# Attention: softmax sums inverted as ten columns on 125 partitions by way of DRAM, the multiply on GpSimd, and a residual write that is not waited for

**Profile.** The page is one execution under the profiler, slowest core; times in us unless marked ns, Lnnn a source line. Parts: engine busy times, 40 slices in busy tenths (PEclk is TensorE's granted clock), DMA queues, the critical chain, the costliest instruction groups (busy, mean ns, idle before and its releaser), DMA issues. The chain is left out here.

```text
span 3991.4 us, 43842 instructions
## 1 busy us (share of the span) xinstructions
PE 2938.3 (74%) x13239; PEld 2075.3 (52%) x13240; DVE 1734.2 (43%) x3263; ACT 992.4 (25%) x2149; POOL 645.2 (16%) x375
## 2 busy tenths in 40 slices
PE   5888649966888872998578588956865578887735
PEld 3555526545766742665264366644634456766523
DVE  6677651134677622333524511031132357666323
ACT  1222320103665620111201211110111245665100
POOL 0000000000554512111100000000010024555032
PEclk9999869987998875999788799968977788898766
DMA  6000360210000014886420300005321100000154
GB/s 240 0 0 0 71 204 1 50 47 8 6 5 3 0 29 146 289 297 210 117 105 2 84 0 11 0 25 169 99 76 32 50 11 3 5 3 0 26 166 130
DMA packets 129057, 271.56 MB, mean 68 GB/s; under 512 B 40666, under 2 KB 41898, under 8 KB 127667
## 3 DMA queue, kind: packets, MB, share of 16 engines
q1 hardware_dynamic: 52723, 132.58, 11.2%
q10 hardware_dynamic: 46848, 92.38, 7.0%
q0 software_dynamic: 29376, 45.16, 3.8%
HBM read 190.83 MB, written 79.14 MB: 68 GB/s over the span
## 5 line engine op out<-in xcount | busy, mean ns | idle before, releaser
L947 POOL TENSOR_TENSOR probs_lo<-x,probs_hi 125x1250 fp32r<-125x1250 f32 x160 | 460.1, 2878 | 1692.9 <-ACT x L919 1498.3
L1001 DVE TENSOR_REDUCE mx<-ps 125x1 f32<-125x500 f32 (+1 forms) x480 | 271.0, 587 | 128.1 <-PE ps L792 115.0
L917 ACT ACTIVATE probs_hi<-ps 125x500 fp32r<-125x500 f32 (+1 forms) x480 | 254.0, 529 | 248.0 <-PE ps L801 245.3
L243 PE MATMUL ps<-onehot_src,onehot_dst 125*128 x1200 | 259.4, 355 | 42.0 <-DVE onehot_dst L219 15.2
L218 DVE TENSOR_SCALAR onehot_src<-iota,src_f 125x1250 f16 x400 | 218.0, 545 | 114.1 <-PE ps L243 101.8
L792 PE MATMUL ps<-K_hi_lo,Q_hi_twice 128*125 128x500 f32 (+1 forms) x480 | 198.9, 421 | 83.4 <-DVE mx L1001 74.7
L919 ACT ACTIVATE x<-ps 125x500 f32<-125x500 f32 (+1 forms) x480 | 255.9, 533 | 0.0
L1488 DVE COPY yb<-ps 78x512 f32<-78x512 f32 (+1 forms) x100 | 68.3, 688 | 357.3 <-PE ps L1423 253.6
L1423 PE MATMUL ps<-w2s,hT 128*78 128x512 f32 (+1 forms) x480 | 220.4, 606 | 3.2 <-ACT hT L1448 3.2
L800 PE MATMUL ps<-Q_hi_twice,K_hi_lo 128*125 128x500 f32 (+1 forms) x480 | 197.2, 411 | 33.6 <-DVE Q_hi_twice L980 15.3
L243 PEld LDWEIGHTS ps<-onehot_src,onehot_dst 125*128 x1200 | 121.5, 102 | 173.6 <-issue 119.3
(11 more groups left out here) (351 smaller groups left out, 5391.8 us busy)
## 6 DMA issues: line engine op xcount, KB each, us to landing
room<-in_L_ffn_w_p ACTq DMA_DIRECT2D x72, 512.0 KB, 5.5
w2s<-in_L_ffn_w ACTq DMA_DIRECT2D x72, 512.0 KB, 6.7
buf<-zeros SPq DMA_DIRECT2D x37, 512.0 KB
slabs<-ah_spill SPq DMA_DIRECT2D x20, 585.9 KB
xb<-buf SPq DMA_DIRECT2D x64, 156.0 KB
yb<-yb POOLq DMA_DIRECT2D x64, 156.0 KB, 7.0
xb<-buf SPq DMA_DIRECT2D x36, 250.0 KB
tv<-in_L_ffn_tv_W_p SPq DMA_DIRECT2D x2, 4096.0 KB
```

Of the source, the lines that this page charges most:

```text
L243: mm_ = pe.matmul(ps[:, 3 * half + c, 0:cn], ohd[:, slot, :].rearrange("p o n -> p (o n)"), ohs[:, slot, c0:c0 + cn].rearrange("p o n -> p ...
L917: act.activation(PH[:, t % 2, c0:c0 + cn], ps[0:P, ST + n, 0:cn], ACT.Exp, scale=SCALE).then_inc(p_hi, 1)
L947: pool.tensor_tensor(PL[:, t % 2, :], PT[:, t % 2, :], PH[:, t % 2, :].bitcast(fp32), ALU.subtract)\
L1001: v.tensor_reduce(mx[:, t, n:n + 1], ps[0:P, SQ + cc % 2, 0:cn], AX.X, ALU.max)\
```

**Old kernel.**

- time, median of three (us): 3995.57
- the profiled execution's own time (us): 3993.08
- its span (us): 3991.4
- mean granted TensorE clock: 0.842
- busy: PE, DVE, ACT, POOL (us): 2938.3, 1734.2, 992.4, 645.2
- maxima, L1001, x480 (us busy): 271.0
- remainders, L947, x160 (us busy): 460.1
- reciprocals, L1015, x80 (ns each): 1709 to 1712
- small DMA write to DRAM, then the read that waits for it: issued at (us): 24.3, 25.5

**Reference program.**

```python
def _L0_ffn_ref(x, ...):                     # x: 1 x 1250 x 512; L3_ffn adds biases
    x1 = layernorm(x, ln1_g, ln1_b)
    ...
    scores = jnp.einsum('bqhd,bkhd->bhqk', q, k) * dh ** (-0.5)
    p = jax.nn.softmax(scores, axis=-1)
    attn_out = jnp.einsum('bhqk,bkhd->bqhd', p, v).reshape(B, S, H) @ wo
    x = x + attn_out
    ...
```

**Change tried.** The sums of a head (one row of 1250) go from the copy in SBUF to DRAM, come back as 125 partitions by ten columns, are inverted there by one instruction of VectorE, go to DRAM again and come back spread over 64 partitions. SyncE issues these transfers, with waits between them. GpSimd multiplies the head's result by the inverse in two pieces (600 and 650 columns), after the fifth remainder of the next head. The residual's write gets a semaphore of its own, on which ScalarE and SyncE wait at the start of attention, no longer the first block. Therefore the weight wo (and its bias), which lies in x's place, is loaded during attention, no longer in the second block.

```diff
-def loads_beside(block, sem, pairs):
+def loads_beside(block, sem, pairs, later=()):
     if pairs:
         @block.sync
         def _(sp):
+            for dst, src, done in later:
+                sp.dma_start(dst, src).then_inc(done, 16)
             for dst, src in pairs:
                 sp.dma_start(dst, src).then_inc(sem, 16)
             sp.wait_ge(sem, 16 * len(pairs))
...
+        sums = sb("sums", [P, 2, T])
+        INV = ((0, 600, room(DH, (600,))), (600, N - 600, sb("inv", [DH, N - 600])[:, :]))
...
+                def turn_sums(h):
+                    sp.wait_ge(ctx_out, h * 3 + 4)
+                    sp.dma_start(sums_dram[0:1, :], cu[DH:DH + 1, :]).then_inc(sums_in, 16)
+                    sp.wait_ge(sums_in, h * 32 + 16)
+                    sp.dma_start(sums[:, 0, :], sums_dram[0, :].rearrange("(p q) -> p q", p=P)).then_inc(sums_in, 16)
+                    sp.wait_ge(inv_ready, h + 1)
+                    sp.dma_start(sums_dram[1, :].rearrange("(p q) -> p q", p=P), sums[:, 1, :]).then_inc(inv_in, 16)
+                    sp.wait_ge(inv_in, h * 48 + 16)
+                    for c0, cn, inv in INV:
+                        sp.dma_start(inv[:, :], sums_dram[1, c0:c0 + cn].partition_broadcast(DH)).then_inc(inv_in, 16)
+
                 load_weights(0, 1)
-                with sp.Fori(1, H) as h:
-                    load_weights(h, h + 1)
+                sp.wait_ge(spare_free, 32)
+                for dst, src in late_loads:
+                    sp.dma_start(dst, src).then_inc(late_in, 16)
+                load_weights(1, 2)
+                load_weights(2, 3)
+                with sp.Fori(0, H - 3) as h:
+                    load_weights(h + 3, h + 4)
+                    turn_sums(h)
+                with sp.Fori(H - 3, H) as h:
+                    turn_sums(h)
+                sp.wait_ge(late_in, 16 * len(late_loads))
...
                 def between(h, j, chunk, has_next, has_second):
-                    act.wait_ge(norm_out, h * HALF + 1)
+                    act.wait_ge(norm_out, h * 2 + 2)
...
+                act.wait_ge(spare_free, 32)
...
-                with pool.Fori(0, H) as h:
-                    for t in range(T):
+                def normalise(h, j, chunk, so_far):
+                    pool.wait_ge(p_lo, so_far)
+                    pool.wait_ge(inv_in, h * 48 + 48)
+                    pool.sem_inc(cu_ready, 1)
+                    for c0, cn, inv in INV:
+                        pool.tensor_tensor(ctxT[DH * j:DH * j + DH, chunk, c0:c0 + cn].rearrange("p o n -> p (o n)"),
+                                           cu[0:DH, c0:c0 + cn], inv[:, :], ALU.mult).then_inc(norm_out, 1)
+                    pool.wait_ge(norm_out, h * 2 + 4)
+
+                last = []
+
+                def tiles(h, j, those, has_next, has_second):
+                    for t in those:
                         remainder(h, t)
+                        if last and t == HALF - 1:
+                            normalise(*last[0], h * T + (HALF + 2))
+
+                def between(h, j, chunk, has_next, has_second):
+                    last[:] = [(h, j, chunk)]
+
+                schedule(pool, tiles, between)
+                normalise(*last[0], H * T + 2)
...
-                def finish(h, j, chunk, m):
-
-                    if m == 0:
-                        v.wait_ge(ctx_out, h * 3 + 4)
-                    c0 = PIECE * m
-                    v.reciprocal(inv[:, m % 2, :], cu[DH:128, c0:c0 + PIECE]).then_inc(inv_ready, 1)
-                    v.wait_ge(inv_ready, h * HALF + (m + 1))
-                    v.tensor_tensor(ctxT[DH * j:DH * j + DH, chunk, c0:c0 + PIECE].rearrange("p o n -> p (o n)"),
-                                    cu[0:DH, c0:c0 + PIECE], inv[:, m % 2, :], ALU.mult).then_inc(norm_out, 1)
+                def invert(h):
+
+                    v.wait_ge(sums_in, h * 32 + 32)
+                    v.reciprocal(sums[:, 1, :], sums[:, 0, :]).then_inc(inv_ready, 1)
...
-                        if last and t < HALF:
-                            finish(*last[0], t)
+                        if last and t == 2:
+                            invert(*last[0])
...
-                for m in range(HALF):
-                    finish(*last[0], m)
+                invert(*last[0])
...
+        x_out = ctx.enter_context(k.semaphore(nc, k.name("x_out")))
...
-        norm_rows(nc, k, x, res, have_stats=True, beside=in_two(rowtiles(x_spill), x) + [(g1[:, :], a[pre + "ln1_g_c"]), (b1[:, :], a[pre + "ln1_b_c"]),
+        norm_rows(nc, k, x, res, have_stats=True, later=[(to, what, x_out) for to, what in in_two(rowtiles(x_spill), x)],
+                  beside=[(g1[:, :], a[pre + "ln1_g_c"]), (b1[:, :], a[pre + "ln1_b_c"]),
...
-                          beside=[(wv, kchunks(a[pre + "wv"])), (wo[:, :, :], kchunks(a[pre + "wo"]))]
+                          beside=[(wv, kchunks(a[pre + "wv"]))]
```

More of the change, by code:

```diff
@@ L347, in in_two, with norm_rows @@
     return [(dst[0:120], src[0:120]), (dst[120:P], src[120:P])]
-def norm_rows(nc, k, x, xn, xT=None, affine=None, eps=1e-5, beside=(), have_stats=False):
+def norm_rows(nc, k, x, xn, xT=None, affine=None, eps=1e-5, beside=(), have_stats=False, later=()):
     with ExitStack() as ctx:
@@ L369, in norm_rows @@
         with nc.Block() as block:
-            loads_beside(block, loaded, beside)
+            loads_beside(block, loaded, beside, later)
             @block.vector
@@ L679, in values, with attention @@
         rows_product(nc, k, terms, None, copy_rows(V))
-def attention(nc, k, x1, w_qk, b_qk, Vall, ctxT, room, spare):
+def attention(nc, k, x1, w_qk, b_qk, Vall, ctxT, room, spare, spare_free, late_loads, sums_dram):
     H, DH = 8, 64
-    HALF, PIECE = 5, 250
+    HALF = 5
     SCALE = DH ** -0.5
@@ L716, in attention @@
         cu = room(128, (N,))
-        inv = room(DH, (2, PIECE))
+        sums = sb("sums", [P, 2, T])
+        INV = ((0, 600, room(DH, (600,))), (600, N - 600, sb("inv", [DH, N - 600])[:, :]))
         mx, mr, negm = sb("mx", [P, T, 3]), sb("mr", [P, T]), sb("negm", [P, T + 1], f32r)
@@ L723, in attention @@
         negm_ready, inv_ready, norm_out = (sem(n) for n in ("negm_ready", "inv_ready", "norm_out"))
+        sums_in, inv_in, late_in, cu_ready = (sem(n) for n in ("sums_in", "inv_in", "late_in", "cu_ready"))
         max_steps, p_hi, p_lo, lo_done = sem("max_steps"), sem("p_hi"), sem("p_lo"), sem("lo_done")
@@ L942, in _ @@
                 pool.sem_inc(p_lo, 2)
+                pool.sem_inc(norm_out, 2)
                 def remainder(h, t):
@@ L956, in _ @@
                 v.sem_inc(w_split, 1)
-                v.sem_inc(norm_out, 1)
                 v.memset(K2[DH:DH + 1, :, :].bitcast(fp32), 1.0).then_inc(ones_set, 1)
@@ L1037, in between @@
                         take_projections(h + 2, j)
-                    last[:] = [(h, j, chunk)]
+                    last[:] = [(h,)]
                 take_v(0)
@@ L1556, with __init__ @@
 class Room:
-    def __init__(self, tile):
-        self.flat, self.used = tile[:, :, :].rearrange("p a b -> p (a b)"), 0
+    def __init__(self, tile, used=0):
+        self.flat, self.used = tile[:, :, :].rearrange("p a b -> p (a b)"), used
     def __call__(self, partitions, shape):
@@ L1618, in add_relu, with transformer @@
     return {"vector": lambda v, i, psum: v.scalar_tensor_tensor(x[:, i, :], psum, 0.0, x[:, i, :], ALU.max, ALU.add)}
-def transformer(nc, k, a, x128, pre, E_, F, cap, func, keep_last, buf, ybuf, x_spill, out=None):
+def transformer(nc, k, a, x128, pre, E_, F, cap, func, keep_last, buf, ybuf, x_spill, sums_dram, out=None):
     with ExitStack() as ctx:
@@ L1639, in transformer @@
             spare = Room(x128)
-            wo, bo, biased = spare(128, (C, D)), spare(P, (1, D))[:, 0, :], sb(c2, "biased", [P, 2, D])
+            wo, bo = spare(128, (C, D)), spare(P, (1, D))[:, 0, :]
+            biased = Room(x128, spare.used)(P, (2, D))
             with ExitStack() as c3:
@@ L1643, in transformer @@
                 norm_rows(nc, k, res, xn, ctxT, (g1, b1),
-                          beside=[(wv, kchunks(a[pre + "wv"])), (wo[:, :, :], kchunks(a[pre + "wo"]))]
-                          + ([(bv[:, 0, :], row(a[pre + "bv"])), (bo[:, :], a[pre + "bo"].partition_broadcast(P))]
-                             if bias else []))
+                          beside=[(wv, kchunks(a[pre + "wv"]))]
+                          + ([(bv[:, 0, :], row(a[pre + "bv"]))] if bias else []))
             split(nc, k, [(ctxT, *pair)])
             values(nc, k, pair, wv, bv, Vplace[0:P])
-            attention(nc, k, pair, a[pre + "wqk"], a[pre + "bqk"] if bias else None, Vplace[0:P], ctxT, room, spare)
+            attention(nc, k, pair, a[pre + "wqk"], a[pre + "bqk"] if bias else None, Vplace[0:P], ctxT, room, spare, x_out,
+                      [(wo[:, :, :], kchunks(a[pre + "wo"]))]
+                      + ([(bo[:, :], a[pre + "bo"].partition_broadcast(P))] if bias else []), sums_dram)
```

(6 more changed lines are left out.)

**After the run.** The edit saved 2.3% of the run time.

The changed kernel takes 3901.06 us (median of four, 3896.91 to 3906.15) against 3992.57 us for the kernel before on the same chip: 91.5 us less, ratio 0.9774 with a 95% interval of 0.9754 to 0.9794.

What follows compares the result with a forecast made beforehand. VectorE was taken to set the pace in a head's first half. Per layer 6 x (9.5 - 2) - 4 = 41 us, two layers 82 us, plus 1 us for the write: predicted 3913 us, range 3885 to 3952.

Steps and rivals of the forecast that it cites:

- The main cause: First half of a head: VectorE sets the pace, inversions start 5.5 us apart, TensorE waits for the maxima; 10.7 us lost.
- 9.5 us off: Heads with predecessor and successor: removing inversion and multiply from VectorE takes about 9.5 us off each.
- The multiply's stall: GpSimd between fifth and sixth remainder: multiply adds some 3 us where it idles 0.56; 2 us stall a head kept.
- Last head and tail: End of each layer: GpSimd limits the last head (+3 us); tail swaps 10.9 us on VectorE for transfers and multiply (+1).
- By way of DRAM: Four small transfers a head, about 1.5 us each, have until the head's fifth remainder, so they hide.
- The residual's write: First block of a layer: not awaiting the write gives 1 us; awaited small loads stand behind its 2.4 MB.
- six heads: Heads of a layer with both a predecessor and a successor; each gains 9.5 us less 2 us of stall.

**Why the prediction was right.**

**The main cause.** Before, VectorE took longer for a tile of the first half head than TensorE: maxima of about 1.6 us, a reciprocal of 1.71 us and a multiply of up to 3.12 us made 5.5 us and more in most tiles, against the 3.44 us at which TensorE runs when nothing holds it. The larger part of the excess was waiting: the multiply lasts 0.41 us when GpSimd is idle, and such a tile took 3.80 us. TensorE's next scores wait for the maxima, so every such tile took VectorE's time. The change brings VectorE below 3.44 us; TensorE's wait for the maxima falls from 74.7 to 10.0 us over both layers, and a head falls from 56.8 to 49.2 us in the first layer and from 57.9 to 50.2 us in the second. The two attention blocks account for 87.3 us of the profiled execution's 92.7.

**The size of the gain per head.** Forecast were 9.5 us off and 2 us back, 7.5 us net; measured were 7.6 and 7.7 us net. The two terms can be priced as well: with the multiply left out altogether, the heads of the first layer in which nothing else was held up took 47.4 us, which is 9.4 us off, and the change's 49.2 us are 1.8 us above that. The 49.2 us are a mean of heads that alternate between 48.5 and 50.1 us, so that the stall is 1.1 us in one and 2.7 us in the next; the forecast had no such alternation, and that the mean comes so near its 2 us is in part luck.

**The multiply's stall.** The forecast had GpSimd's multiply of 3 us stall each head by 2 us after slack. Its size was right on the mean, its picture was too simple. ScalarE waits 3.28 us for GpSimd in the head looked at, but GpSimd then runs gapless at 2.86 us a remainder, against TensorE's 3.44, and wins 2.3 us back over four remainders. And when the multiply was left out, the attention blocks became only 10 to 12 us shorter, not the 36 us of the forecast's terms (2 us in each of twelve heads, 6 us in the last head and tail of each layer), since VectorE's subtraction that splits off the remainder of the next weights was then held by a whole GpSimd instruction in every other head of the first layer (3.34 us instead of 0.69, 4 us more head). So this run does not price the stall by itself: taking the multiply away uncovers another wait of the same kind.

**Last head and tail.** Forecast was 4 us back per layer, 3 in the last head, where GpSimd is the limit, and 1 in the tail. From VectorE's copy of the last head's V to the first matmul of the product behind attention, 49.4 us became 53.7 in the first layer and 49.6 became 52.6 in the second: 4.2 and 3.1 us. The tail's share, from TensorE's last matmul of the attention to that product, is 0.7 and 0.3 us. With the multiply left out, the first layer's stretch was 47.9 us instead of 53.7, 5.8 us for both places together, against 6 us by the forecast's sizes.

**By way of DRAM.** It was forecast that the transfers hide. In the head looked at they do: a dependent transfer follows 1.25 to 1.46 us after the one before it, and GpSimd starts the multiply 0.35 us behind its fifth remainder. Only at the end of a layer they show, where GpSimd waits 11.0 us for them and the remaining copies. But the forecast counted the ten-column inversion into the gain, and it isn't needed for it: with five reciprocals of 1.70 us kept on VectorE and only the multiply moved the kernel took 3889.2 us, and with only the inversion moved and the multiply kept on VectorE 3900.7 us, against 3901.1 and 3895.9 us for both moved. Either half of the change ends most of TensorE's wait for the maxima (7.4 us are left with the multiply alone moved, 28.4 us with the inversion alone moved, 10.0 us with both, of 74.7), and the second half brings nothing more that could be told apart in the time.

**The residual's write.** Forecast was 1 us for not waiting for the write of x to DRAM, since small loads that are still waited for stand behind it. In the profile the first block is as long as before (17.55 and 17.57 us). The four small loads were issued behind 2.4 MB in one queue, which fits; a run with the loads issued first, which would show it, is not among these. With the wait put back in the changed kernel the time was 3891.1 us beside 3895.9 without it. Done alone in the kernel before, this part measured 9 us faster, in an interval from 2 to 16 us. The forecast's 1 us lies outside that interval. The trace shows no place for the 9 us, and it stays open.

**What is left over.** The forecast said 82 us (six heads of 7.5 us less 4 us, in each of two layers) and 91.5 were measured. The attention blocks became 42.2 us shorter in the first layer, where this sum gives 41, and 45.1 us in the second, where six heads gave 48.0 us instead of 45 and the end took back 3.1 instead of 4. The other 4 us or so of the 91.5 lie outside attention, and nothing shows that the change made them: one stretch of unchanged code alone varies by 16.5 us between profiled executions.

**What to carry to other kernels.**

When two engines take turns at a tile, compare their time per tile, waits included. Here whatever brought VectorE's time down to TensorE's 3.44 us gave the whole gain, and what went beyond gave nothing that could be measured: moving the multiply alone (3889 us) or shrinking the inversion alone (3901 us) was worth as much as both (3896 and 3901 us). So try the cheapest half first, and price an item by leaving it out, but look in the trace for what takes its place.

Look for VectorE instructions with two operands in SBUF that come up just behind the start of a GpSimd instruction: here one of 0.69 us took 3.34, almost the whole GpSimd instruction more. Where such a pair recurs, short GpSimd instructions at that point (1.50 us here), or a start 0.4 us earlier (0.69 us here), can be worth more than the instruction's own duration suggests. And before a wait for a transfer is taken out, look at what else the block waits for: here small loads issued behind the transfer in the same queue were still awaited, and the block stayed at 17.6 us.

**What the runs showed of the hardware.**

VectorE and GpSimd held each other up by whole instructions here. A VectorE subtraction of two SBUF operands (128 by 512) lasted 0.68 us alone and up to 3.35 us when a GpSimd remainder had started just before it; in the version with the multiply on VectorE it ended 0.55 us after the remainder did (1164.46 + 3.31 = 1167.77 against 1164.37 + 2.85 = 1167.22). The same holds of the multiply before, 0.41 us alone and up to 3.12 us. It works the other way too: GpSimd's 650-column multiply lasted 1.55 us alone and 2.02 us with that subtraction in its way. The maxima, which read PSUM, kept their length: 0.68 us for 500 columns in the middle of a remainder as well as with GpSimd idle. The Trainium skill, page "SBUF — State Buffer", section "Who interferes with whom", says that a VectorE instruction with two SBUF inputs contends with a GpSimd instruction that reads SBUF, and in "SBUF: two separate sides" that the one that starts first holds the shared ports for its whole length while the other blocks fully. The trace agrees: 0.68 us alone, and 3.31 us when the subtraction came 0.09 us behind the start of a remainder of 2.85 us.

What was not expected is how the phase between the two engines locks. Every head runs the same instructions, yet the subtraction that splits the weights was held in every head of the version with the multiply on VectorE (51.2 us, five times), and in every second head of the one without the multiply (51.3 and 47.4 us in turn). Whether it came 0.08 us behind the start of a remainder or 0.30 us ahead of it made a head 4 us longer or not.

The 1250 sums of a head took VectorE 8.6 us as five reciprocals of 250 columns on 64 partitions, which hold the same sums (1.71 us each), and 0.20 us as one of ten columns on 125 partitions. These two shapes do not tell whether the time goes by columns or by elements.
